# A gated feed-forward on eight cores: parts of a sigmoid's rounding on GpSimd, and a last slice in two halves

**Trace summary.** How to read it: one execution, slowest core, us unless ns; L and a number is a source line. 1 busy time by engine, 2 the same in 40 slices (tenths; PEclk the granted TensorE clock), 3 DMA queues, 4 the chain that set the end, 5 groups by cost and what they waited for, 6 DMA issues and landing times.

```text
span 240.3 us, 3338 instructions; the slowest of 8 cores (236.4 to 240.3 us)
## 1 busy us (share of the span) xinstructions
PE 201.1 (84%) x1144; PEld 171.8 (71%) x1144; DVE 183.2 (76%) x390; ACT 146.5 (61%) x265; POOL 122.3 (51%) x129
## 2 busy tenths in 40 slices
PE   0579199239999999999999509998999999999994
PEld 0469058128788887888888409876888787989993
DVE  0559199978999755699999779876678977875665
ACT  2166446835789845799999589695145540076451
POOL 5175445740054900599998089735279200464341
PEclk9999769956999999999999855999999999999998
DMA  5999742000000000100000999000000400000001
GB/s 116 257 322 254 236 118 91 1 0 0 0 3 0 0 1 28 62 0 0 3 0 14 323 303 376 35 0 0 1 3 0 133 22 0 0 3 0 3 1 44
DMA packets 7184, 16.54 MB, mean 69 GB/s; under 512 B 2264, under 2 KB 4864, under 8 KB 6656
## 3 DMA queue, kind: packets, MB, share of 16 engines
q1 hardware_dynamic: 6864, 16.32, 22.4%
q10 hardware_dynamic: 304, 0.01, 0.1%
HBM read 15.28 MB, written 1.05 MB: 68 GB/s over the span
## 4 chain that ended last, share of the span: by engine, by line
PE 41%; DVE 23%; ACT 13%; DMA 9%; issue 6%; POOL 5%; SPq 2%; DVEq 0%; POOLq 0%; ACTq 0%
PE ps L1252 18%; DMA ubuf<-in_ctxT 9%; DVE gbuf L742 5%; ACT ps L1164 3%; PE ps L1265 3%; DVE ubuf L777 2%; DVE amx L725 2%; DVE sigbuf L736 2%; PE ps L1287 2%; PE ps L1650 2%; PE ps L1655 2%; PE ps L1651 2%; ACT sigbuf L1138 2%; ACT gbuf L1142 2%; POOL rs L372 2%
## 5 line engine op out<-in xcount | busy, mean ns | idle before, releaser
L1252 PE MATMUL ps<-xqh,wTh 128*128 128x512 f32 x94 | 37.5, 399 | 0.0
L1252 PE MATMUL ps<-xql,wTh 128*128 128x512 f32 x94 | 36.7, 390 | 0.0
L1252 PE MATMUL ps<-xqh,wTl 128*128 128x512 f32 x94 | 36.6, 390 | 0.0
L1265 PE MATMUL ps<-ones,ident 128*128 128x128 f32 x204 | 28.6, 297 | 7.3 <-DVE amx L777 6.4
L1265 PEld LDWEIGHTS ps<-ones,ident 128*128 128x128 f32 x204 | 27.1, 211 | 8.4 <-DVE amx L777 6.9
L434 POOL TENSOR_SCALAR gbuf<-gbuf,sg 128x512 f32<-128x512 f32 x20 | 23.4, 1193 | 15.0 <-DVE gbuf L747 15.0
L667 DVE TENSOR_REDUCE amx<-gbuf 128x1 f32<-128x512 f32 x24 | 15.7, 681 | 6.9 <-ACT gbuf L1081 6.9
L1252 PEld LDWEIGHTS ps<-xql,wTh 128*128 128x128 f32 x94 | 17.6, 188 | 3.7
L1252 PEld LDWEIGHTS ps<-xqh,wTl 128*128 128x128 f32 x94 | 17.7, 188 | 3.4
L1252 PEld LDWEIGHTS ps<-xqh,wTh 128*128 128x128 f32 x94 | 17.7, 188 | 3.4
L992 DVE SCALAR_TENSOR_TENSOR ubuf<-ps,ubuf 128x256 f32<-128x256 f32 x32 | 13.7, 479 | 7.7 <-PE ps L1252 7.6
(11 more groups left out here) (320 smaller groups left out, 556.6 us busy)
## 6 DMA issues: line engine op xcount, KB each, us to landing
xwbuf<-in_L_ffn_ff_w SPq DMA_DIRECT2D x2, 2048.0 KB, 19.2
x<-in_x SPq DMA_DIRECT2D x4, 512.0 KB, 12.0
ubuf<-in_ctxT SPq DMA_DIRECT2D x2, 1024.0 KB, 16.9
xwbuf<-in_L_ffn_q_w SPq DMA_DIRECT2D x1, 1024.0 KB, 6.8
xwbuf<-in_L_ffn_o_w SPq DMA_DIRECT2D x1, 1024.0 KB, 10.2
gbuf<-in_L_ffn_w_gate SPq DMA_DIRECT2D x1, 768.0 KB, 22.3
ubuf<-in_L_ffn_w_up SPq DMA_DIRECT2D x1, 768.0 KB, 19.7
ubuf<-in_L_ffn_w_down SPq DMA_DIRECT2D x1, 768.0 KB, 24.7
```

What stands on the lines that cost most here:

```text
L1252: ins = mm(out_, w[w_], v[v_], start=start and n == 0, stop=stop and n == 2, skip_group_check=True)
L1265: mm(ps[:, bank_, 0:P], ident[:], ones[:], start=True, stop=True, skip_group_check=True)
```

**Old kernel.**

- time, median of 3 runs: 242.62 us (240.19 to 242.72)
- profiled execution: 242.12 us; span 240.3 us on its slowest core (236.4 to 240.3)
- busy share PE / DVE / ACT / POOL: 84% / 76% / 61% / 51%
- chain that ended last, by engine: PE 41%, DVE 23%, ACT 13%, DMA 9%, issue 6%, POOL 5%
- L742 DVE, the products of the slices: 6 x 2406 ns, 14.4 us; 5% of the chain
- L736 DVE, the roundings of the sigmoid: 2% of the chain
- L434 POOL, the pieces of 512 tokens: 20 x 1193 ns, 23.4 us

**Task.**

```python
x = act_qdq(x)                                  # scale = max|x| / 32767, round, clip
up = act_qdq(x @ lpbq_dequant(w_up).T)          # 768 columns
gate = act_qdq(x @ lpbq_dequant(w_gate).T)
sig = fixed_qdq_u16(jax.nn.sigmoid(gate))       # clip(round(s * 65536), 0, 65535) / 65536
gate = act_qdq(gate * sig)                      # needs max|gate * sig|
o = act_qdq(gate * up)
return o @ lpbq_dequant(w_down).T
```

**Modification.** GpSimd rounds the second half (1,024 tokens, two pieces) of the sigmoid of slice 2, after its pieces of slice 3, and of slice 5, between its fourth and fifth sign product; DVE rounds only the first half of these two slices. For slice 5, ACT computes the magnitude and DVE the product in two halves; the partial maximum gets one more column. The waits count the added increments.

```diff
+            def sigmoid_round(m):
+                pool.wait_ge(g_sig, m + 1)
+                for c in range(NCH // 2, NCH):
+                    piece = sig[:, m % 2, CH * c:CH * c + CH]
+                    nc.gpsimd.tensor_scalar(piece, piece, 65535.0 / 65536.0, MAGIC16, ALU.min, ALU.add).then_inc(g_rnd, 1)
+            def sign_product(m):
+                nc.gpsimd.tensor_tensor(sgng[:, m], sgng[:, m], sgnu[:, m], ALU.mult).then_inc(sgn_ready, 1)
...
             for m in range(1, KF):
                 for c in range(NCH):
                     piece = g[:, m, CH * c:CH * c + CH]
                     nc.gpsimd.tensor_scalar(piece, piece, sg[:, 1:2], MAGIC, ALU.mult, ALU.add).then_inc(g_rnd, 1)
+                if m == 3:
+                    sigmoid_round(2)
             pool.wait_ge(u_ev, KF // 2)
-            for m in range(KF):
-                nc.gpsimd.tensor_tensor(sgng[:, m], sgng[:, m], sgnu[:, m], ALU.mult).then_inc(sgn_ready, 1)
+            for m in range(4):
+                sign_product(m)
+            sigmoid_round(5)
+            for m in range(4, KF):
+                sign_product(m)
...
             def g_sround(m):
                 dve.wait_ge(g_sig, m + 1)
-                nc.vector.tensor_scalar(sig[:, m % 2, :], sig[:, m % 2, :], 65535.0 / 65536.0, MAGIC16, ALU.min, ALU.add)\
-                    .then_inc(g_sq, 1)
+                own = sig[:, m % 2, 0:N // 2 if m in (2, 5) else N]
+                nc.vector.tensor_scalar(own, own, 65535.0 / 65536.0, MAGIC16, ALU.min, ALU.add).then_inc(g_sq, 1)
             def g_product(m):
                 dve.wait_ge(g_abs, m + 1)
                 dve.wait_ge(g_sq, m + 1)
-                nc.vector.tensor_tensor_reduce(g[:, m, :], g[:, m, :], low16(sig[:, m % 2, :], U16), 1.0, 0.0,
-                                               ALU.mult, ALU.max, amx[:, 40 + m:41 + m]).then_inc(g_prod, 1)
+                if m == 2:
+                    dve.wait_ge(g_rnd, 3 * NCH + NCH // 2)
+                for h, part in enumerate((slice(0, N // 2), slice(N // 2, N)) if m == KF - 1 else (slice(0, N),)):
+                    if h:
+                        dve.wait_ge(g_abs, m + 2)
+                        dve.wait_ge(g_rnd, 6 * NCH)
+                    nc.vector.tensor_tensor_reduce(g[:, m, part], g[:, m, part], low16(sig[:, m % 2, part], U16), 1.0, 0.0,
+                                                   ALU.mult, ALU.max, amx[:, 40 + m + h:41 + m + h]).then_inc(g_prod, 1)
...
-                    act.wait_ge(g_rnd, NCH * m)
+                    act.wait_ge(g_rnd, NCH * m + (NCH // 2 if m > 3 else 0))
...
             def g_magnitude(m):
                 act.wait_ge(g_sig, m + 1)
-                nc.scalar.activation(g[:, m, :], g[:, m, :], ACT.Abs, bias=nmagic[:]).then_inc(g_abs, 1)
+                for part in (slice(0, N // 2), slice(N // 2, N)) if m == KF - 1 else (slice(0, N),):
+                    nc.scalar.activation(g[:, m, part], g[:, m, part], ACT.Abs, bias=nmagic[:]).then_inc(g_abs, 1)
```

More of the change, by code:

```diff
@@ L761, in _ @@
             dve.wait_ge(u_red, NCH * KF // 2)
-            dve.wait_ge(g_prod, KF)
+            dve.wait_ge(g_prod, KF + 1)
             nc.vector.tensor_reduce(pmax[:, 1:2], amx[:, 24:24 + NCH * KF // 2], AX.X, ALU.max)
-            nc.vector.tensor_reduce(pmax[:, 2:3], amx[:, 40:40 + KF], AX.X, ALU.max).then_inc(mx_part, 1)
+            nc.vector.tensor_reduce(pmax[:, 2:3], amx[:, 40:41 + KF], AX.X, ALU.max).then_inc(mx_part, 1)
             for i in range(2):
@@ L1155, in _ @@
             act.wait_ge(kw_mm, 1)
-            act.wait_ge(g_prod, KF)
+            act.wait_ge(g_prod, KF + 1)
             nc.scalar.copy(kwc, bank2(0)).then_inc(kw_ready, 1)
```

**Estimate beforehand.** It took DVE and ACT, both full and pacing each other, to bound the changed stretch. Slice 2 gave -0.45 us, slice 5's half rounding -0.57, the split product +0.1: about -0.9, so 241.7 us, range 240.0 to 243.0.

**Effect.** The edit cost 2.1% of the run time.

The changed kernel took 247.19 us (median of 6 runs), the kernel before 242.67 us (6 runs); the ratio is 1.0209 with a 95% interval of 1.0148 to 1.0269. It is slower by about 5 us (3.6 to 6.5 by that interval), where 0.9 us less was forecast.

A forecast was written before the change was run, and what follows sets the result against it.

The forecast's parts named there:

- What bounds the stage: From product of slice 2 to slice 5, DVE (5.63 us a slice) and ACT (5.60) pace each other; ending the product earlier moves the end.
- The saving on DVE: In slice 5 DVE saves another half rounding, about 0.57 us of 1.21.
- Splitting the last product: At slice 5, two half products of about 1.15 us each against 2.27 for the whole, so 0.1 us more.
- The price of a moved piece, 1.17 us: On GpSimd, each moved rounding piece costs 23.43 / 20 = 1.17 us.
- GpSimd is done ahead of DVE at slice 5: GpSimd ends four sign products at 131.4 and two pieces at 133.7, before the first half product ends near 134.05.
- The way to the other side: Min-and-add pieces take 2 us on GpSimd; product 2 waits to 117.7, last half product to 135.4; about 243.1 us.
- The forecast sum: Over the changed stretch: -0.45 - 0.57 + 0.1, about -0.9 us.
- the 0.5 us at slice 2: The product of slice 2 starts some 0.45 us earlier on DVE, started 0.5 us after its magnitude before; DVE keeps that.

**Why the prediction was wrong.**

It forecast 0.9 us less; the time rose by 2.1% (1.5% to 2.7%), about 5 us. The main cause: the rounding that was moved contains a minimum, and on GpSimd a piece of 128x512 with minimum and add takes 1.92 us, where one with multiply and add takes 0.69 undisturbed. GpSimd works in program order, so the slow pieces also made everything behind them late, and DVE waited for it twice. With the minimum replaced by a multiplication by 1.0, all else the same, the stage between the rounding of slice 0 and the scale of the gated product took 40.3 us, against 45.1 with the minimum and 40.7 in the kernel before; the time was 240.42 us against 241.13. With the order of the two operations turned, the minimum still there, a piece took 1.92 us and the stage 44.6. Of the 4.4 us that the stage grew, 3.9 came by the end of the last product and 0.5 from TensorE's clock behind it.

**What bounds the stage: right, with one term left out.** DVE and ACT pace each other, and what ends the last product earlier or later moves the end: the product ended 3.9 us later, the stage grew by 4.4, and the rest of the kernel took 101.8 us where it had taken 101.9. The term left out is the clock of TensorE, which spreads the maxima behind the last product. It did that in 0.71 us at a granted clock of 1.00 on five of eight cores before, and in 1.22 us at 0.50 on all eight after. In both kernels TensorE's large matmuls ended some 32 us into the stage and small ones with pauses followed; the spread came 39.2 us into it before and 43.1 after, there behind 4.20 us of idling. The idling alone does not decide it: on the slowest core before, the clock was 0.50 after 1.16 us, and with slice 2's rounding alone moved it was 0.50 to 0.56 after 0.21 to 1.16.

**The saving on DVE: right.** Half a rounding took 0.68 us instead of 1.21 (1.25 beside GpSimd). Splitting the last product costs 0.1 us: with the halves alone, and no rounding moved, it took 2.36 us instead of 2.27.

**The price of a moved piece, 1.17 us: this step failed, twice over.** It was the mean of twenty GpSimd pieces of the same shape, 23.43 / 20, with another pair of operations. First, the pair matters: 1.92 against 0.69. Second, a mean was no price at all. The twenty pieces have a median of 0.70 and a longest of 2.73 us, because a piece stands still while DVE runs a product (2.3 us; the piece takes up to 2.73) or a whole rounding (1.25; the piece takes 1.66). The first twelve took 12.07 us in the changed kernel, the other eight 11.38, and the last eight took as long in the kernel before (110.79 to 122.17). The Trainium skill (SBUF — State Buffer, "Who interferes with whom") says that a DVE instruction with two SBUF inputs, or in a two-port mode, and a GpSimd instruction that reads SBUF block each other, and that a reduction blocks nobody. The multiply-and-add pieces agree: 0.70 us beside a reduction, up to 2.73 under a product. The minimum pieces do not: one ran from 136.09 to 138.01 across a half product from 136.52 to 137.77, and both took about their usual time, 1.92 and 1.25 us (1.21 undisturbed).

The row that warned was in the trace of the kernel before. Two GpSimd instructions of one shape, with other operations, differ there by 2.6 times (min/median/max in ns):

```profile
L467 POOL TENSOR_SCALAR gbuf<-x,gbuf x2: 1218/1220/1223, 177.2 to 178.4; 128x256 f32<-128x256 f32 x2
...
L473 POOL TENSOR_SCALAR x<-x,shift x2: 472/472/472, 179.8 to 180.2; 128x256 f32<-128x256 f32 x2
```

The upper one subtracts and multiplies, the lower one adds and multiplies. The upper one also takes both of its scalars from memory, so the rows alone do not say which of the two it is; they say that the shape is not the price.

**GpSimd is done ahead of DVE at slice 5 (133.7 us on the time axis of before): failed, by 4.5 us.** Counted from the stage's start, GpSimd's last moved piece was forecast to end at 36.3 us (133.7 - 97.36) and ended at 40.85 (140.01 - 99.16). The first pair of pieces brought 1.7 of it, the eight older pieces behind it 2.0 (11.4 us instead of 9.4 by the mean), the second pair 1.6; four sign products gave 0.8 back. DVE waited 1.81 us ahead of the product of slice 2 and 2.37 us ahead of the last half product. The product of slice 2, forecast to start 0.45 us earlier, started 0.9 later. The two moves together cost more than the sum of their parts: with slice 2's rounding alone moved the stage was 1.9 us longer, with slice 5's alone 0.8, with both 4.4.

**The way to the other side was named and mis-sized.** The prediction put pieces of 2 us as its strongest risk and gave that +0.5 us. It let the slower pieces delay each product for itself, and forgot that the first pair moves GpSimd's whole queue, so that the second pair starts late. An estimate with its own numbers: at 2 us a piece the first pair costs 1.7 us more, so the last half product starts at 137.1 instead of 135.4 and ends near 138.2, about 2 us later than in the kernel before. That is close to the 1% whose chance it put at 0.07. The eight older pieces, 2.0 us dearer than by the mean, and the clock came on top.

**What the idea is worth without the minimum.** The forecast sum was -0.9 us. With the multiplication and with GpSimd's last two sign products held back until the last product is done, the stage took 39.9 us, 0.8 less than before, and the time was 240.88 us against 242.05 (ratio 0.9967, 0.9937 to 0.9998). So the size came out, but in part by luck. The holding back, worth 0.4 us, was not in the forecast: without it the stage took 40.3 us, hardly less than with the last product in halves and nothing moved (40.4). And the 0.5 us at slice 2 has another cause as well: GpSimd was waiting for the sigmoid when the product of slice 1 started, and that product took 2.29 us instead of 2.76. DVE then waited 0.45 us for ACT's magnitude, so the half rounding saved there bought almost nothing more. Against the two cores of the kernel before on which the product of slice 1 took 2.29 us (stage 40.2 and 40.3), the gain is 0.4. What did come as forecast is slice 5: the step from the product of slice 4 to that of slice 5 fell from 5.6 to 5.1 us. That run leaves the clip of the two half slices out, so it is no replacement.

What makes the minimum slow inside GpSimd is open; the runs show only that it does, first or second in the pair.

**What to carry to other kernels.**

Before work goes to another engine, look for a row with the same operations on that engine, not only the same shape; without one, put in the dearest row of that shape (here 2.73 us), and see whether the forecast survives it. Read a group's min, median and max before using its mean: a mean over blocked and free instructions prices neither. And when an engine in program order gets a detour, carry the delay through everything behind it up to the next place where another engine waits for it.

**What the runs showed of the hardware that was not expected.**

GpSimd's minimum-and-add takes 1.917 to 1.941 us for 128x512 on all eight cores of the changed kernel, 2.8 times its undisturbed multiply-and-add of 0.69. It does not stand still under a DVE product as that one does (1.92 us across a half product, where multiply-and-add takes up to 2.73 under a whole one); the longest seen was 2.23 us, with slice 5's rounding alone moved.

A DVE product that starts just after a GpSimd instruction is longer by most of what that one has left: 1.68 us instead of 1.21 when a sign product had 0.6 us left, 1.58 when one had 0.5 left, and 1.21 again when the sign products were held back. The product of slice 1 took 2.76 us before and 2.29 after, by whether a piece on GpSimd had just begun. Such hits, and the clock of TensorE at the end of the stage, make the spread of 40.2 to 41.2 us between the cores of one execution.
